# Second pair's far round and second static round moved behind tiles of the last pass; the sixth group's steps loaded into a buffer of their own

### Which function is being tuned?

```python
center = einsum('nchw,oc->nohw', x, w_center)
step = relu(einsum('nchw,oc->nohw', x, w_step))
prob = sigmoid(einsum('nchw,oc->nohw', x, w_prob))
offset = transpose(center * step, (0, 2, 3, 1))
th = minimum(round(gh + offset[..., 0]), h - 1)
tw = minimum(round(gw + offset[..., 1]), w - 1)
tgt = mod((th * w + tw).astype(int32), h * w)
sample = grid.at[tgt].set(grid)            # last writer wins
gx = 2 * sample[..., 0] / (h - 1) - 1
gy = 2 * sample[..., 1] / (w - 1) - 1
sampled = grid_sample_bilinear(x, (gx, gy))
proped = sampled * prob + x * (1 - prob)
out = x * prob + proped * (1 - prob)
```

### Which lines change?

last_drain loses far_items and the second static round of pair 1. The static round goes behind tile 0 (in finish_list), ahead of the near rounds; the far round goes behind tile 10. On GpSimd send_far of pair 1 moves behind the three near gathers. The windows of the sixth group are loaded into planes, a buffer that is free by then, and three issues of last_drain on SyncE change places. The third output slot of the last pass moves off the keys, which now live longer.

```diff
+FAR_AT = 10
-        assert tile_n <= keys_n
+        assert tile_n <= tbuf_n + cbuf_n + 8 * N_MAIN
-        o3_slots = [obuf[:, 1, :], obuf[:, 0, :], first_only[:, 0:tile_n]]
+        o3_slots = [obuf[:, 1, :], obuf[:, 0, :], first_only[:, past_keys:past_keys + tile_n]]
...
+                if own_windows(p, group):
+                    sp.wait_ge(s_free, PAIRS * (GROUPS + 1))
+                    for b in range(PAIR):
+                        sp.dma_start(win_of(n, planes)[:, b], windows(p, b, group * (P * N_MAIN), n)
+                                     ).then_inc(s_win_last, 16)
+                    return
                 if not (isinstance(group, int) and group == 0 and p == 0):
-                    sp.wait_ge(s_near, at_group(group, p))
+                    sp.wait_ge(s_near, at_group(group, p) - (1 if p == PAIRS - 1 and group == GROUPS else 0))
...
                 store_steps(last, GROUPS, N_TAIL)
-                store_best(last, GROUPS - 2, N_MAIN)
                 load_windows(last, GROUPS - 1, N_MAIN)
                 load3_rows(1)
-                store_best(last, GROUPS - 1, N_MAIN)
+                store_best(last, GROUPS - 2, N_MAIN)
                 load_windows(last, GROUPS, N_TAIL)
                 load3_rows(2)
+                store_best(last, GROUPS - 1, N_MAIN)
                 store_best(last, GROUPS, N_TAIL)
...
                 set_far_rounds(p)
-                far_items(p)
                 for part in nears:
                     part(GROUPS - 1, N_MAIN)
-                near_round(p, 1, p * STATIC + 1, *SLICES[1])
                 for part in nears:
                     part(GROUPS, N_TAIL)
...
                 if t == 0:
-                    set_near_rounds(PAIRS - 1)
-                    near_items(PAIRS - 1)
+                    near_round(p, 1, p * STATIC + 1, *SLICES[1])
+                    set_near_rounds(p)
+                    near_items(p)
                     dve.wait_ge(s_table, (GROUPS + 1) * 16 * PAIRS)
+                if t == FAR_AT:
+                    far_items(p)
...
                 n_far = pool.value_load(rounds_i[0:1, 2 * p + 1:2 * p + 2], min_val=1, max_val=PER)
-                send_far(p, n_far)
+                if p == 0:
+                    send_far(p, n_far)
                 send_counts(p, 1)
...
                 with pool.Fori(STATIC, n) as r:
                     gather_near(p, r, SPARE)
+                if p:
+                    send_far(p, n_far)
```

More of the change, by code:

```diff
@@ L193, in build @@
         at += rival_n
+        past_keys = at
         tbuf = first_only[:, at:at + tbuf_n].rearrange("p (m n) -> p m n", m=MIXED)
@@ L269, in build @@
         s_win = sem("s_win")
+        s_win_last = sem("s_win_last")
         s_around = sem("s_around")
@@ L336, in of_images, with win_of, own_windows @@
             return ap[:, 0:PAIR * n].rearrange("q (b i) -> q b i", b=PAIR)
-        def win_of(n):
-            return win[:, 0:SIDE * PAIR * (n + 2)].rearrange("q (b s i) -> q b s i", b=PAIR, s=SIDE)
+        def win_of(n, ap=win):
+            return ap[:, 0:SIDE * PAIR * (n + 2)].rearrange("q (b s i) -> q b s i", b=PAIR, s=SIDE)
+        def own_windows(p, group):
+            return p == PAIRS - 1 and group == GROUPS - 1
         conv_v = ps_b[:, 2, 0:W]
@@ L898, in finish_list @@
             def finish_list(t):
+                p = PAIRS - 1
                 if t == 0:
-                    set_near_rounds(PAIRS - 1)
-                    near_items(PAIRS - 1)
+                    near_round(p, 1, p * STATIC + 1, *SLICES[1])
+                    set_near_rounds(p)
+                    near_items(p)
                     dve.wait_ge(s_table, (GROUPS + 1) * 16 * PAIRS)
+                if t == FAR_AT:
+                    far_items(p)
             kn_all = keys[:, 0, :]
@@ L1048, in best_of @@
                     e = planes_of(n)
-                    v = win_of(n)
                     begin(group, 0)
-                    dve.wait_ge(s_win, (group + (GROUPS + 1) * p + 1) * (16 * PAIR))
+                    if own_windows(p, group):
+                        v = win_of(n, planes)
+                        dve.wait_ge(s_win_last, 16 * PAIR)
+                    else:
+                        v = win_of(n)
+                        own = 1 if p == PAIRS - 1 and group == GROUPS else 0
+                        dve.wait_ge(s_win, (group + (GROUPS + 1) * p + 1 - own) * (16 * PAIR))
                     found = [ts(e[s * SIDE + k], v[:, :, s, k:k + n], float(-((s - 1) * W + k - 1)),
```

### Where does the old version spend its time?

The page is one execution under the profiler, slowest core; times in us unless marked ns, Lnnn a source line. Parts: engine busy times, 40 slices in busy tenths (PEclk is TensorE's granted clock), DMA queues, the critical chain, the costliest instruction groups (busy, mean ns, idle before and its releaser), DMA issues.

```text
span 2233.2 us, 27396 instructions
## 1 busy us (share of the span) xinstructions
PE 1779.8 (80%) x9000; PEld 1065.8 (48%) x9000; DVE 1741.2 (78%) x2670; ACT 1285.2 (58%) x1566; POOL 333.4 (15%) x307
## 2 busy tenths in 40 slices
PE   6999899978688798832688878888888888888886
PEld 3555455545354455421454445444444544455553
DVE  4544755586676755489999988999999999999998
ACT  6866666567465566521466555656656556655554
POOL 0000000030000524410456255400000000000000
PEclk9999999999799899966899998999999999999998
DMA  7999999999799999983799999999999999999996
GB/s 301 387 393 407 396 399 394 411 375 357 269 365 377 373 394 403 402 308 98 302 425 423 426 426 426 424 429 430 430 429 428 429 428 428 428 429 428 427 428 263
DMA packets 168827, 864.94 MB, mean 387 GB/s; under 512 B 27725, under 2 KB 76638, under 8 KB 117520
## 3 DMA queue, kind: packets, MB, share of 16 engines
q1 hardware_dynamic: 144624, 689.07, 77.2%
q10 hardware_dynamic: 14400, 163.85, 17.3%
q0 software_dynamic: 9696, 10.68, 1.5%
HBM read 516.95 MB, written 349.73 MB: 388 GB/s over the span
## 4 chain that ended last, share of the span: by engine, by line
DMA 34%; PE 27%; DVE 23%; issue 10%; SPq 4%; ACT 2%; DVEq 0%; ACTq 0%; POOLq 0%
DMA fbuf<-sampled_rows 18%; DMA ring<-x 12%; PE ps_a L650 6%; DVE obuf L1278 5%; PE ps_a L621 5%; PE ps_b L657 5%; DVE obuf L1270 4%; PE ps_b L591 3%; PE ps_b L621 3%; PE ps_a L601 3%; DVE first_only L1278 3%; DVE first_only L1270 2%; DMA steps<-obuf 2%; PE ps_b L601 1%; SPq L404 1%
## 5 line engine op out<-in xcount | busy, mean ns | idle before, releaser
L743 ACT ACTIVATE zbuf<-ps_b 128x800 f32<-128x800 f32 x400 | 329.1, 823 | 511.8 <-PE ps_b L657 503.5
L650 PE MATMUL ps_a<-ident,fbuf 128*128 128x128 f32 x2500 | 377.2, 293 | 292.4 <-DMA fbuf<-sampled_rows 140.2
L657 PE MATMUL ps_b<-ring,w_gt 128*128 128x400 f32 x1600 | 599.3, 521 | 2.5 <-ACT zbuf L743 2.3
L650 PEld LDWEIGHTS ps_a<-ident,fbuf 128*128 128x128 f32 x2500 | 286.1, 147 | 416.7 <-DVE obuf L1270 222.1
L657 PEld LDWEIGHTS ps_b<-ring,w_gt 128*128 128x128 f32 x1600 | 300.8, 198 | 250.0 <-ACT zbuf L743 84.7
L746 ACT ACTIVATE zbuf<-zbuf,mhalf 128x800 f32<-128x800 f32 x400 | 385.1, 963 | 13.0
L1270 DVE TENSOR_TENSOR obuf<-ps_a,ring 128x640 f32<-128x640 f32 x335 | 263.6, 820 | 47.8 <-PE ps_a L650 33.0
L724 ACT COPY fbuf<-ps_a 128x1024 f32<-128x1024 f32 x200 | 199.5, 1016 | 120.7 <-PE ps_a L621 120.7
L621 PE MATMUL ps_a<-first_only,mix 128*128 128x512 f32 x532 | 252.7, 608 | 10.4 <-ACT first_only L690 9.7
L1278 DVE SCALAR_TENSOR_TENSOR obuf<-zbuf,obuf 128x3200 f32<-128x3200 f32 x67 | 234.0, 3493 | 6.8
L1281 DVE TENSOR_TENSOR obuf<-ring,obuf 128x3200 f32<-128x3200 f32 x67 | 233.9, 3492 | 2.3
(11 more groups left out here) (190 smaller groups left out, 1678.2 us busy)
## 6 DMA issues: line engine op xcount, KB each, us to landing
ring<-x SPq DMA_DIRECT2D x200, 1600.0 KB, 19.9
fbuf<-sampled_rows SPq DMA_DIRECT2D x100, 1600.0 KB, 24.1
sampled_rows<-fbuf SPq DMA_DIRECT2D x100, 1536.0 KB, 8.6
out<-obuf ACTq DMA_DIRECT2D x67, 1600.0 KB, 11.8
out<-first_only ACTq DMA_DIRECT2D x33, 1600.0 KB
products<-first_only SPq DMA_DIRECT2D x384, 25.0 KB
first_only<-products SPq DMA_DIRECT2D x48, 200.0 KB, 6.1
obuf<-steps SPq DMA_DIRECT2D x24, 303.0 KB, 8.1
```

What stands on the lines that cost most here:

```text
L650: mm = pe.transpose(flat[:, r * P:(r + 1) * P], sampled[:, j * PART + r, :], ident[:, :])
L657: mm = pe.matmul(ps_b[:, (j % 2) * 2 + h, 0:W], w_gt[:, :], f[:, j * HALF + h, :], start=True, stop=True)
L743: nc.scalar.activation(rows, ps_b[:, (j % 2) * 2:(j % 2) * 2 + HALF, 0:W], ACT.Sigmoid).then_inc(s_sg, 1)
```

### What were the times without the change?

| what | value |
|---|---|
| time, median of 3 runs | 2230.82 us (2228.06 to 2231.12) |
| profiled execution | 2234.79 us, its span 2233.2 us |
| VectorE (DVE) busy | 1741.2 us, 78% |
| TensorE (PE) busy | 1779.8 us, 80% |
| ScalarE (ACT) busy | 1285.2 us, 58% |
| GpSimd (POOL) busy | 333.4 us, 15% |
| DMA | 864.94 MB, mean 387 GB/s |
| each ring<-x, fbuf<-sampled_rows, out<-obuf transfer | 1600.0 KB |

### What happened to the run time?

The edit hardly moved the run time (+0.19%).

| | before | changed |
|---|---|---|
| median, 12 runs each | 2231.89 us | 2236.06 us |
| range | 2228.06 to 2234.32 | 2233.69 to 2239.68 |
| span of the profiled execution | 2233.2 us | 2237.3 us |

The ratio is 1.0019, 95% interval 1.0012 to 1.0027: slower, by 4.2 us. The bytes moved are the same, 864.94 MB.

The account below looks back on a forecast made before the run. VectorE's chain was taken to bound the stretch between passes, DMA and VectorE together the last pass. Terms -23.8 (drain) + 6.0 (static round) + 27 (idle DMA) = +9 us gave 2240 us, range 2227 to 2253 us.

Parts of the forecast that it names:

- The drain loses 17.8 us of far round and 6.0 us of static round: Drain between the passes: far round (17.8 us) and static round (6.0 us) removed, so tile 0 starts 23.8 us earlier.
- loading the sixth group's windows into their own buffer: Drain: the sixth group's windows, loaded early, keep the room of the removed rounds from turning into a wait.
- The static round comes back behind tile 0: Last pass, behind tile 0: VectorE is the pace and DMA runs dry, so 6.0 us are given back.
- The far round cannot run when VectorE reaches it: Behind tile 10: VectorE arrives at 1171.7 us and waits for s_ffree, raised by GpSimd only behind three near gathers.
- VectorE resumes near 1211 us, a stall of 39 us: Far round behind tile 10: gathers done perhaps at 1202 us, then the rivals' exchange; VectorE stalls 39 us.
- 9 us of exchange: Far round behind tile 10: exchange of rivals after GpSimd's gathers, 9 us, estimated from the drain's round.
- Transfers in flight cover 23 us of the stall: Stall behind tile 10: at most two tiles' worth, six transfers of 1,600 KB, cover 23 us at 424 GB/s.
- 27 us of idle DMA: Last pass behind tile 10: stall 39 plus one tile 11 less cover 23 leaves about 27 us of DMA lost.
- GpSimd stays in time for tile 50: Last pass: GpSimd, despite its later far work, is still in time for tile 50; no cost in the sum.
- Sum +9 us, 2240 us: Whole kernel: -23.8 + 6.0 + 27 = +9 us, slower, 2240 us; chance of slower 0.73.
- the idle term: Last pass, around the stall behind tile 10: the +27 us of idle DMA in the sum.
- the lead at tile 1: Last pass, after the static round is given back: kernel 17.8 us ahead up to tile 10.

### Why was the prediction right, and which terms were off?

The main cause of the 4.2 us: behind tile 10 of the last pass VectorE stood 33.1 us at the far round, that is, did no tile while it found the far items and exchanged them with GpSimd, 16.6 us of them waiting until GpSimd had finished its third near gather, and the DMA, which sets the pace of the last pass, lost 25 us of traffic by it. That is more than the 18.7 us that the shorter drain had won. With the far round left out altogether the kernel took 2213.74 us, 17.8 us less than the kernel before, and the far round behind tile 10 put 22.3 us on that. Of these 22.3 us the order on GpSimd made 6.4: with the far round served behind two gathers instead of three VectorE stood 21.6 us, the cost was 15.9 us, and the kernel took 2229.67 us, a little less than the kernel before (ratio 0.9987, 0.9976 to 0.9998). The direction was forecast rightly and by the right mechanism; the size was about half of the 9 us forecast.

- *The drain loses 17.8 us of far round and 6.0 us of static round, and tile 0 starts 23.8 us earlier.* It started 25.3 us earlier, 1.4 us of which were there before the drain's near work began. No wait came up on VectorE in place of the removed rounds (none of it is idle from 996.46 us to tile 0), as the forecast had it from loading the sixth group's windows into their own buffer; that this needed the buffer is not shown, as no run took it away.
- *The static round comes back behind tile 0 and gives its 6.0 us back, so that 17.8 us remain.* At tile 1 the lead was 18.7 us. With the far round put back into the drain, and only the static round and the windows changed, the kernel took 2232.87 us against 2231.54, ratio 1.0002 (0.9992 to 1.0012): moving the static round and the windows was worth nothing that the runs can tell from zero.
- *The far round cannot run when VectorE reaches it, since GpSimd raises s_ffree only behind its three gathers.* Right, and the step that decides the direction. VectorE arrived at 1171.2 us (forecast 1171.7). Serving the far round behind two gathers took this 16.6 us wait away, brought one of 4.9 us for the rivals, and took 6.4 us off the time; reaching it two tiles earlier lengthened the wait to 28.5 us and put 13.9 us on.
- *VectorE resumes near 1211 us, a stall of 39 us.* Mis-sized: 1204.3 us, 33.1 us. The forecast let the last gather end at 1202 us and added 9 us of exchange. The exchange was right (1195.1 to 1204.3 us, 9.2 us); the gather's end was 7 us too late in the forecast, as VectorE was released at 1195.1 us. Against the kernel before, where GpSimd went on at 1231.4 us, that is 36.3 us earlier. The third gather's first issue accounts for 14.9 of them, its 16 issues for 11.6 (below), and the store of near rows, 3.4 us in the nearly idle DMA instead of 12.8 in the full one, for 9.4.
- *Transfers in flight cover 23 us of the stall.* Mis-sized the other way. The stand plus the 12.3 us of the first tile behind it, less the lost traffic of 25.4 us, leaves a cover of 20 us; 18 us with the far round served behind two gathers and 20 us with it at tile 8 (21.6 + 12.3 - 15.7 and 44.8 + 12.3 - 37.6). This cover is a remainder, not transfers counted in flight. The windows show less of them: the DMA was full until about 1189 us, 18 us into the stand, and from 1171 to 1204 us it moved 8.1 MB in all (421 x 9 + 380 x 9 + 60 x 15), as much as five transfers of 1,600 KB where six were assumed. The rest of the cover is traffic during the first tile (139 GB/s), for which the forecast had none: it named only the new store, one tile after the stand, while the next load of sampled rows went out at 1208.9 us, 4.6 us after it.
- *27 us of idle DMA, and idle DMA in that pass is lost.* 25.4 us were lost, and the times of four kernels (no far round, and stands of 21.6, 33.1 and 44.8 us) follow the lost traffic to about 3 us. That 27 came so close is luck in part: the stand was forecast 6 us too long and the cover 3 us too long, and the two errors work against each other.
- *GpSimd stays in time for tile 50.* Right: it issues its last transfer at 1438 us, and the last pass did not run dry behind it; the DMA moves 426 GB/s from 1275 to 1475 us and 430 from 1475 to 1575.
- *Sum +9 us, 2240 us.* +4.2 us: 1.6 us of the difference is in the idle term and 0.9 us in the lead at tile 1. The remaining 2 us or so stay open: the terms are read from one profiled execution, and by the medians the far round cost 22.3 us where its profile shows 25.4 us of traffic lost.

A page of the Trainium skill bears on the step that idle DMA is lost in a full pass: "SBUF — State Buffer", section "SBUF: two separate sides", puts the peak of the SBUF ports through which transfers between HBM and SBUF go at about 436 GB/s. The trace agrees so far: the windows in which the DMA is full run at 421 to 430 GB/s, none above it, and from 1250 us to the end the changed kernel moved 420 GB/s where the kernel before moved 419, so the lost traffic was not made up.

### What carries over to other kernels?

Work moved out of a stretch where the DMA idles into one where it is full is paid there by the time that the consuming engine stands still, plus one tile, less what the transfers in flight cover (about 20 us here); stands of 21.6, 33.1 and 44.8 us cost 15.9, 22.3 and 36.3 us. This rule is fitted to these three, with the cover as the remainder, and misses them by up to 3 us. A stand under some 8 us (20 less a tile of 12) should then be free, which is an estimate that no run tried. Before moving one side of an exchange between two engines, look up when the other side can answer: 16.6 of the 33.1 us of this stand were a wait set by the partner's queue order and not by the amount of work, and serving it one gather earlier made the stand 11.5 us shorter. Where an exchange must sit in a full pass, order the partner's queue so that it is ready first; here that alone turned +4.2 us into about -2 us against the kernel before.

### What did the runs show of the hardware?

GpSimd's indirect DMA issues were faster while VectorE stood. In the third gather of the changed kernel (timeline of GpSimd) two issues beside VectorE's L1299 and L1302 (1164.24 to 1171.26 us) took over 3 us, the ones behind them 1 us:

```profile
1165.07 3.53 POOL L1396 DMA_INDIRECT moved<-sampled_rows,pin  x1 [0.30 <-issue]
1168.91 3.22 POOL L1396 DMA_INDIRECT moved<-sampled_rows,pin  x1 [0.30 <-issue]
1172.43 1.00 POOL L1396 DMA_INDIRECT moved<-sampled_rows,pin  x1 [0.31 <-issue]
```

From the first issue to the end of the last the 16 took 25.4 us (1161.05 to 1186.45), where the kernel before needed 37.0 us for its third gather (1175.90 to 1212.91) with seven long issues instead of two. So the stand shortened itself: the gather that VectorE waited for was 11.6 us quicker to issue.

The pattern holds beyond this gather. From 1050 to 1450 us in the changed kernel 34 indirect issues took over 1.5 us. Each of them lies beside one of the two long VectorE instructions (3.49 us, both inputs in SBUF) and ends 0.84 to 0.95 us after it, as a 1 us issue would that could begin only at the end of that instruction. The 14 issues that overlap one of the two and still took 1 us had all begun before L1299 did. A plain DMA issue of GpSimd was not held up: the store of near rows issued at 1144.09 us, in the middle of an L1299 (1141.53 to 1145.02), took 0.59 us, as it did at 1191.71 us with VectorE idle. But its copy of pin from SBUF, started beside L1302 at 1157.30 us, took 2.86 us where it took 0.19 at 1048.12.

"SBUF — State Buffer", section "SBUF: two separate sides", of the Trainium skill describes an exclusive lock on a port pair that VectorE and GpSimd share: whichever starts first holds it for its whole instruction, and a VectorE instruction with two inputs in SBUF does so only against a GpSimd instruction that reads SBUF. The rows fit that: what is slowed is the copy from SBUF and the issues that take their row numbers from SBUF (pin and pi), and an issue that had started first is not. No run here changed the VectorE instructions, so the lock is not shown to be the cause.

TensorE's granted clock was 0.50 (the 1.2 GHz level) while it had nothing to do, 1180 to 1204 us, and still 0.50 from 1204 to 1208 us; from 1208 to 1212 it was 0.84. The tile behind the stand took 12.3 us instead of 11.2, with three short waits of VectorE for TensorE's L664 (0.69, 0.24 and 0.36 us), where most tiles of the full stretch have none. The same three waits stand in tile 0 of both kernels. That the low clock makes them is not shown by a run.
